# Mixture of experts, attention, mixture of experts: the first stage routes its tokens in four groups of tiles (4, 8, 8, 12) instead of three (12, 8, 12)

### What does this kernel compute?

```python
def _layernorm(x, axis=-1, eps=1e-05):
    m = jnp.mean(x, axis=axis, keepdims=True)
    v = jnp.var(x, axis=axis, keepdims=True)
    return (x - m) / jnp.sqrt(v + eps)

def _L0_ffn_ref(x, Wr, br, W1, b1, W2, b2):
    K = 2
    E = Wr.shape[-1]
    scores = jnp.einsum('bsd,de->bse', x, Wr) + br
    _, topk_idx = jax.lax.top_k(scores, K)
    indicator = jax.nn.one_hot(topk_idx, E, dtype=scores.dtype).sum(-2)
    neg_inf = jnp.asarray(-jnp.inf, scores.dtype)
    weights = jax.nn.softmax(jnp.where(indicator > 0, scores, neg_inf), axis=-1)
    out = jnp.zeros_like(x)
    for i in range(E):
        xi = x * indicator[..., i:i + 1]
        h = jax.nn.relu(jnp.einsum('bsd,dh->bsh', xi, W1[i]) + b1[i])
        yi = jnp.einsum('bsh,hd->bsd', h, W2[i]) + b2[i]
        out = out + yi * weights[..., i:i + 1]
    return out

x = x + 0.5 * _L0_ffn_ref(_layernorm(x), Wr, br, W1, b1, W2, b2)
x = x + _L0_attn_ref(_layernorm(x), Wq, Wk, Wv, Wo, qn_w, kn_w)   # 16 heads of 8
x = x + 0.5 * _L0_ffn_ref(_layernorm(x), Wr, br, W1, b1, W2, b2)
```

### What was edited?

The first stage has four groups, of 4, 8, 8 and 12 tiles. The first of them has no steps and no plan of its own: steps 0 to 4 again need the first 12 tiles, now groups one and two. VectorE applies four tiles' norms, ScalarE 28. VectorE works the norm's scales out three times (4, 8, 20 tiles) instead of twice. The placing of the last group moves beside step 0, and plan and assign of groups three and four go to steps 1, 2, 4 and 5. The exponentials of the gates, which ScalarE did ahead of the stage, come after steps 0 to 3. The padding of V, which GpSimd wrote, is written by ScalarE. TensorE runs four matmuls of 256 columns after the third group is placed, and three more once the second group's scatters have landed, whose results nobody reads.

```diff
-SIZES = ((12, 8, 12), (16, 8, 8))
+SIZES = ((4, 8, 8, 12), (16, 8, 8))
...
-GATES = {(1, 12): 5}
+GATES = {(0, 0): FIRST[0].ph, (0, 1): FIRST[1].ph, (0, 2): FIRST[2].ph, (0, 3): FIRST[3].ph, (1, 12): SECOND[2].ph}
...
-YOURS = 8
+DVE_NORM = (0, 1, 10, 11)
+ACT_NORM = tuple(t for t in range(TILES) if t not in DVE_NORM)
...
-    later = turns[0:2] + routers[0:2] + pick(1) + turns[2:4] + routers[2:3] + turns[4:5] + routers[3:5]
-    later += [("count", 1, 0), ("place", 1, None), ("plan", 0, None), ("assign", 0, None), *pick(2), ("count", 2, 0), ("place", 2, None)]
-    blocks = [routing(0), later]
...
+    A, B, C, last = FIRST
+    blocks = [turn(A.quads) + router(A.quads) + turn(B.quads[:1]) + pick(A.ph), places(A),
+              turn(B.quads[1:]) + router(B.quads), pick(B.ph), places(B), plan(B),
+              turn(C.quads) + router(C.quads) + pick(C.ph) + places(C),
+              turn(last.quads[:2]) + router(last.quads[:1]) + turn(last.quads[2:]) + router(last.quads[1:]) + pick(last.ph)]
...
-    beside = [[[("plan", 1, None), ("assign", 1, None)], [], [("plan", 2, None)], [("assign", 2, None)], [], [], [],
-               [("gates", 0, None), ("gates", 1, None)], [("gates", 2, None)]],
...
+    beside = [[places(last), plan(C)[:1], plan(C)[1:], [], plan(last)[:1], plan(last)[1:], [],
+               [("gates", 0, None), ("gates", 1, None)], [("gates", 2, None), ("gates", 3, None)]],
...
-            link(pool.memset(V[:, :, :, :, :], 0.0))
-            pool.memset(V[:, :, :, :, DH:DH + 1], 1.0).then_inc(consts, 1)
...
-            first = FIRST[0].tiles
-            look(0, first)
-            scales(0, first)
-            for t in range(YOURS):
-                dve.tensor_scalar(XN[:, t, 0:D], X[:, t, :], mv[:, t, 0:1], rout[:, t:t + 1],
-                                  ALU.subtract, ALU.mult).then_inc(xn_ready, 1)
-            look(first, TILES)
+            one, two = FIRST[0].tiles, FIRST[0].tiles + FIRST[1].tiles
+            look(0, one)
+            scales(0, one)
+            apply(t for t in DVE_NORM if t < one)
+            look(one, two)
+            scales(one, two)
             dve.wait_ge(consts, 4)
             dve.wait_ge(r_loaded, 16 * 2)
             aside(ROUTES, ROUTES.blocks[0], link)
-            scales(first, TILES)
+            apply(t for t in DVE_NORM if t >= one)
+            aside(ROUTES, ROUTES.blocks[1], link)
+            look(two, 16)
+            aside(ROUTES, ROUTES.blocks[2], link)
+            aside(ROUTES, ROUTES.blocks[3], link)
+            look(16, 22)
+            aside(ROUTES, ROUTES.blocks[4], link)
+            look(22, TILES)
+            scales(two, TILES)
+            aside(ROUTES, ROUTES.blocks[5], link)
             constants()
-            aside(ROUTES, ROUTES.blocks[1], link)
-            dve.wait_ge(xn_act, TILES - YOURS)
-            dve.wait_ge(consts, 5)
+            aside(ROUTES, ROUTES.blocks[6], link)
             dve.wait_ge(bias_t, 1)
             link(dve.tensor_copy(bias_cols[:, :], bank[7][:, 0:E * (HC + 1)]))
             place_biases(0)
+            aside(ROUTES, ROUTES.blocks[7], link)
+            dve.wait_ge(xn_act, len(ACT_NORM))
+            dve.wait_ge(padded, 2 * 2)
             experts(0)
...
+            act.wait_ge(consts, 1)
+            for b in range(2):
+                pads = V[:, b, :, :, :].rearrange("p c h v -> p (c h) v")
+                act.activation(pads[:, :, DH + 1:], zeros[:, 0, 0:VW - DH - 1].unsqueeze(1).to_broadcast([P, BT * HEADS, VW - DH - 1]),
+                               ACT.Copy).then_inc(padded, 1)
+                act.activation(pads[:, :, DH:DH + 1], zeros[:, 0, 0:1].unsqueeze(1).to_broadcast([P, BT * HEADS, 1]),
+                               ACT.Copy, bias=1.0).then_inc(padded, 1)
             act.wait_ge(scaled, 1)
-            apply(YOURS, FIRST[0].tiles)
-            for n in range(FIRST[0].tiles // 4):
-                empty_turn(n)
+            apply(0, 4)
+            empty_turn(0)
             act.wait_ge(scaled, 2)
+            apply(4, 12)
+            empty_turn(1)
+            empty_turn(2)
+            act.wait_ge(scaled, 3)
             apply(12, 20)
...
-            for G in FIRST:
-                gate(G)
             experts(0)
...
-            fills(ROUTES, ROUTES.blocks[1])
+            for block in ROUTES.blocks[5:8]:
+                fills(ROUTES, block)
             pe.wait_ge(w_copied, 1)
+            warm = w_rows[:, 0:2, :].rearrange("p a d -> p (a d)")
+            pe.wait_ge(routed, FIRST[2].ph + 1)
+            for _ in range(4):
+                pe.matmul(bank[6][:, 0:ST], ident[:, :], warm, start=True, stop=True)
+            pe.wait_ge(scattered[1], FIRST[1].scattered)
+            for _ in range(3):
+                pe.matmul(bank[6][:, 0:ST], ident[:, :], warm, start=True, stop=True)
             experts(0)
```

More of the change, by code:

```diff
@@ L17 @@
 TILES = BATCH * N // P
-SIZES = ((12, 8, 12), (16, 8, 8))
-GROUPS = len(SIZES[0])
+SIZES = ((4, 8, 8, 12), (16, 8, 8))
+GROUPS = max(len(sizes) for sizes in SIZES)
+PIECES = 3
 GT = max(max(sizes) for sizes in SIZES)
@@ L27 @@
 NST = FULL + E - 1
-ENDS = tuple(tuple(2 * sum(sizes[:g + 1]) * P // ST - (E - 1) for g in range(GROUPS - 1)) + (NST,) for sizes in SIZES)
+ENDS = tuple(tuple(max(0, 2 * sum(sizes[:g + 1]) * P // ST - (E - 1)) for g in range(len(sizes) - 1)) + (NST,)
+             for sizes in SIZES)
 LEVELS = ((8, 16), (16, 24))
@@ L38 @@
 PAD = 16
-SEGS = GROUPS * E
+SEGS = PIECES * E
 W2_AT = HID
@@ L57, in __init__ @@
     def __init__(self, f, g):
-        self.f, self.g, self.ph = f, g, GROUPS * f + g
+        self.f, self.g, self.ph = f, g, len(SIZES[0]) * f + g
         self.tiles = SIZES[f][g]
         self.start = sum(SIZES[f][:g])
-        self.final = g == GROUPS - 1
+        self.final = g == len(SIZES[f]) - 1
+        self.pieces = g + 1 - (len(SIZES[f]) - PIECES)
+        self.plan = PIECES * f + self.pieces
         self.first = ENDS[f][g - 1] if g else 0
@@ L71, in __init__ @@
         self.scattered = 16 * 2 * sum(SIZES[i][g] for i in range(f + 1))
-PHASES = [Group(f, g) for f in range(2) for g in range(GROUPS)]
-FIRST = PHASES[:GROUPS]
-SECOND = PHASES[GROUPS:]
+        self.at = self.start if f == 0 and g < 2 else 0
+STAGE = [[Group(f, g) for g in range(len(SIZES[f]))] for f in range(2)]
+FIRST, SECOND = STAGE
+PHASES = FIRST + SECOND
 def whole(f, t):
@@ L84, in whole @@
     if t < near:
-        return ENDS[f][1] + E
+        return ENDS[f][-2] + E
     if t < far:
-        return 2 * far * P // ST + E - 1 + max(0, FIRST[1].start + FIRST[1].tiles - far if f == 0 else 0)
+        return 2 * far * P // ST + E - 1 + max(0, STAGE[f][-1].start - far)
     return NST
@@ L340, in routes, with turn @@
 def routes():
-    q = FIRST[1].quads[0]
-    turns = [("r_turn", n, 0) for n in range(q, q + 5)]
-    routers = [("router", n, 0) for n in range(q, q + 5)]
-    later = turns[0:2] + routers[0:2] + pick(1) + turns[2:4] + routers[2:3] + turns[4:5] + routers[3:5]
-    later += [("count", 1, 0), ("place", 1, None), ("plan", 0, None), ("assign", 0, None), *pick(2), ("count", 2, 0), ("place", 2, None)]
-    blocks = [routing(0), later]
-    r = SECOND[2].quads[0]
-    beside = [[[("plan", 1, None), ("assign", 1, None)], [], [("plan", 2, None)], [("assign", 2, None)], [], [], [],
-               [("gates", 0, None), ("gates", 1, None)], [("gates", 2, None)]],
[L352 to L355, removed]
+    def turn(quads):
+        return [("r_turn", n, 0) for n in quads]
@@ new lines, in router, with places, plan @@
+    def router(quads):
+        return [("router", n, 0) for n in quads]
+    def places(G):
+        return [("count", G.ph, 0), ("place", G.ph, None)]
+    def plan(G):
+        return [("plan", G.ph, None), ("assign", G.ph, None)]
+    A, B, C, last = FIRST
[3 more added lines that the diff above has]
+              turn(last.quads[:2]) + router(last.quads[:1]) + turn(last.quads[2:]) + router(last.quads[1:]) + pick(last.ph)]
@@ new lines, in routes @@
+    ahead = len(blocks)
+    r = SECOND[2].quads[0]
+    beside = [[places(last), plan(C)[:1], plan(C)[1:], [], plan(last)[:1], plan(last)[1:], [],
+               [("gates", 0, None), ("gates", 1, None)], [("gates", 2, None), ("gates", 3, None)]],
+              [[("r_turn", r, 0)] + norm(7, "rnorm"), [("plan", SECOND[1].ph, None), ("router", r, 0)],
+               [("r_turn", r + 1, 0), ("assign", SECOND[1].ph, None)], [("router", r + 1, 0)], pick(SECOND[2].ph),
+               places(SECOND[2]), plan(SECOND[2])[:1], [], plan(SECOND[2])[1:], [],
+               [("gates", SECOND[0].ph, None), ("gates", SECOND[1].ph, None)], [], [], [], [("gates", SECOND[2].ph, None)]]]
@@ L359, in routes @@
         beside[1][29 + t // 3 if t < 16 else 35 + (t - 16) // 2].append(("close", t, None))
-    return blocks + beside[0] + beside[1], beside
+    return blocks + beside[0] + beside[1], beside, ahead
 PREFIX = Plan(first_batch(), lambda i, kind, n: 7)
@@ L365 @@
```

(77 more changed lines are left out.)

### Where does the old version spend its time?

One profiled execution on the slowest core, in us unless ns is written; L12 is line 12 of the kernel. 1 busy time (PEld: TensorE's weight loads), 2 busy tenths in 40 slices (PEclk: granted clock), 3 DMA queues, 4 the chain that ended last, 5 costly groups with the idle time before them and its releaser, 6 DMA issues.

```text
span 932.8 us, 16514 instructions
## 1 busy us (share of the span) xinstructions
PE 797.6 (86%) x5445; PEld 422.7 (45%) x5445; DVE 460.4 (49%) x1739; ACT 748.7 (80%) x1019; POOL 339.2 (36%) x405
## 2 busy tenths in 40 slices
PE   3629999988688988889889888999889879999992
PEld 3527888866521222222222222222212268888881
DVE  7576322465557385323655545434443457422463
ACT  1417888845489989999999999999999947888881
POOL 3677777535601120000210002100570424775552
PEclk9999999999889999999999999999999979999996
DMA  8423433312101000000000000005111012432424
GB/s 248 116 81 87 129 90 84 114 36 68 31 19 46 2 1 1 2 1 1 2 1 2 1 1 2 1 5 177 39 53 26 30 41 59 128 92 81 149 81 136
DMA packets 65098, 52.78 MB, mean 57 GB/s; under 512 B 7846, under 2 KB 58839, under 8 KB 65008
## 3 DMA queue, kind: packets, MB, share of 16 engines
q1 hardware_dynamic: 55920, 34.73, 13.5%
q0 software_dynamic: 9088, 16.94, 5.6%
HBM read 29.56 MB, written 23.90 MB: 57 GB/s over the span
## 4 chain that ended last, share of the span: by engine, by line
PE 52%; ACT 21%; DVE 13%; issue 10%; POOL 1%; DMA 1%; ACTq 0%; SPq 0%; POOLq 0%; DVEq 0%
ACT arena L1357 21%; PE psum L1429 13%; PE psum L1442 12%; PE psum L1532 10%; PE psum L1518 4%; PE psum L1461 3%; PE psum L1494 2%; PE psum L1408 2%; PE psum L1417 2%; PE psum L1472 1%; PE psum L1489 1%; DVE oT L1051 1%; DVE X L1004 1%; POOL chosen_y L777 1%; PE psum L1467 1%
## 5 line engine op out<-in xcount | busy, mean ns | idle before, releaser
L1357 ACT ACTIVATE arena<-psum 128x1024 f32<-128x1024 f32 x512 | 474.4, 1126 | 23.9 <-PE psum L1518 23.6
L1532 PE MATMUL psum<-arena,V 128*16 128x512 f32 x2048 | 270.5, 600 | 14.4 <-DVE oT L1051 13.8
L769 POOL DMA_INDIRECT sorted_x<-XN,dest x128 | 124.4, 972 | 147.0 <-DVE dest L932 109.2
L1330 ACT ACTIVATE arena<-psum,arena 128x256 f32<-128x256 f32 x312 | 138.4, 474 | 32.2 <-PE psum L1429 32.0
L1429 PE MATMUL psum<-arena 128*128 128x256 f32 x624 | 153.1, 390 | 1.6 <-ACT arena L1322 0.9
L1442 PE MATMUL psum<-arena 128*128 128x256 f32 x624 | 150.4, 384 | 0.0
L1518 PE MATMUL psum<-weights 32*128 32x512 f16 x1024 | 101.9, 388 | 43.9 <-ACT arena L1357 38.9
L777 POOL DMA_INDIRECT chosen_y<-own,y_at x108 | 105.8, 980 | 81.2 <-DVE own L1028 56.0
L1429 PEld LDWEIGHTS psum<-arena 128*128 128x128 f32 x624 | 115.7, 196 | 16.5 <-DVE arena L1021 2.3
L1442 PEld LDWEIGHTS psum<-arena 128*128 128x128 f32 x624 | 115.0, 194 | 13.9
L786 POOL TENSOR_TENSOR sq<-qk 128x256 f32<-128x256 f32 x32 | 19.8, 618 | 221.1 <-DVE V L1105 221.1
(11 more groups left out here) (174 smaller groups left out, 761.8 us busy)
## 6 DMA issues: line engine op xcount, KB each, us to landing
xs<-sorted_x SPq DMA_DIRECT2D x78, 130.0 KB, 2.2
weights<-chosen_y SPq DMA_DIRECT2D x5, 1024.0 KB, 5.3
weights<-in_L_ffn_W_dram SPq DMA_DIRECT2D x2, 2048.0 KB, 8.9
weights<-in_L_ffn_W_dram SPq DMA_DIRECT2D x16, 256.0 KB, 6.4
sorted_x<-zeros SPq DMA_DIRECT2D x23, 130.0 KB, 5.4
X<-in_L_attn_x_dram SPq DMA_DIRECT2D x8, 256.0 KB, 4.3
sorted_x<-XN,dest POOLq DMA_INDIRECT x128, 2.3
weights<-chosen_y SPq DMA_DIRECT2D x1, 2048.0 KB, 8.4
```

What stands on the lines that cost most here:

```text
L769: pool.indirect_dma_start(xs_dram, bass.IndirectOffsetOnAxis(ap=dest[:, k, i:i + 1], axis=0), XN[:, i, :], None).then_inc(scattered[G.g], 16)
L1330: act.activation(hid[:, N % 2, c, :], bank[c][:, 0:ST], ACT.Relu, bias=wbuf[:, N % 2, B1_AT + c:B1_AT + c + 1]).then_inc(relu_done, 1)
L1357: act.activation(probs[:, u % PSLOTS, :], psum[:, at:at + 2, :].rearrange("p b n -> p (b n)"), ACT.Exp, scale=UNSCALE).then_inc(exp_done, 1)
L1532: mm = pe.matmul(bank[6][32 * j:32 * j + VW, :], V[:, b % 2, c, 4 * g + j, :], probs[:, u % PSLOTS, j % 2 * 512:(j % 2 + 1) * 512], start= ...
```

### How fast was the old version?

| what | value |
|---|---|
| time, median of 3 runs | 937.12 us (935.63 to 937.48) |
| the profiled execution: its own time | 934.6 us |
| the profiled execution: span | 932.8 us |
| busy TensorE matmul / ScalarE / VectorE / GpSimd | 797.6 / 748.7 / 460.4 / 339.2 us |
| chain that ended last: TensorE / ScalarE / VectorE / issue | 52% / 21% / 13% / 10% |

### What was expected?

Bounds before and in the first expert stage's first steps: GpSimd's scatters, VectorE's selection and counting of the last group, and VectorE's planning. Earlier matmul, warming and spread planning summed 4 + 2 + 2 = 8 us: 929.5 us, range 923 to 935.5.

### Faster or slower?

New time over old: 0.9951, so close to no change.

With the change the kernel takes 932.88 us (median of 16 runs, 929.39 to 935.74), against 937.50 us before (16 runs, 934.64 to 939.63). The ratio is 0.9951, with a 95% interval of 0.9942 to 0.9961: 4.6 us, or 0.5%, faster. The profiled execution after took 932.62 us, close to its median. The one before took 934.6 us, which is 2.9 us under the median of its kernel, so the two spans (932.8 and 930.8 us) understate the gain, and the traces are compared stage by stage.

What follows compares the result with a forecast made beforehand.

Steps and rivals of the forecast that it cites:

- Earlier scatters, a later limit: Before the first expert stage: scatters near 21 us, load near 54, but VectorE holds the first matmul to 63; 4 us gained.
- the extra selection and count on VectorE: Ahead of the first expert stage: one more selection (3.4 us) and count on VectorE, last group's selection ending near 62 us.
- Warming: First eight matmuls of the first expert stage: warming TensorE takes up to 2 us more off their 3.75 us.
- Planning spread over more steps: Steps 0 to 5 of the first expert stage, limited by VectorE: 1 to 3 us gained, though the last placing joins.
- V's padding: GpSimd's padding of V moved off it: leaves an idle GpSimd, worth nothing.
- That the gain stays: After the first steps: steps are TensorE's at 3.9 us, GpSimd's results have slack, attention starts earlier by the same 8 us.

### Why was the prediction right, and where it was wrong?

The prediction was 929.5 us, 8 us faster, within 923 to 935.5 us; the kernel takes 932.88 us, 4.6 us faster. The direction and the range held. The sum was 4 us from an earlier first matmul, 2 us from warming TensorE with matmuls whose results nobody reads, and 2 us from spreading VectorE's planning of the later steps. The traces have 5.5, 1.5 and -2.3 us there: the first was larger, the second near, and the third had the wrong sign. That the sum still lies in the range is in part luck, as the surplus of the first makes up for some of what the third lost.

**The main cause of the gain.** The first expert matmul starts 5.5 us sooner, at 61.49 instead of 66.96 us, and it takes a pair of things to make it so: the first rows are scattered 8 us sooner, because a group of four tiles can be counted first, and the work that VectorE and ScalarE used to do between selecting the last group and the first matmul (the placing of the last group, the biases, the exponentials of the gates) is moved out of the way. Four groups with the old order behind them had their first rows loaded from 52.1 us instead of 60.4, and still started the first matmul at 66.81 (66.96 before): 938.21 us, ratio 1.0008. The new order with three groups started at 65.26, as TensorE waited for the load until 63.3, and had given the time back by step 4, where it waited for VectorE's assign of the second group, held up by the placing moved ahead of it: 938.74 us, ratio 1.0006. Both together, without the warming matmuls, started at 60.62 and took 934.18 us, ratio 0.9950, which is the ratio of the whole change, 0.9951.

**Earlier scatters, a later limit: right, but its size was not.** The first scatter was expected near 21 us and came at 19.54; the first load near 54, and it came at 52.35; the last selection was to end near 62 and ended at 59.5. That a first matmul near 58 would be allowed by the scatters and denied by VectorE was the point of that step, and the trace shows it: the matmul came at 61.49, expected 63, so this term was 5.5 us and not 4. What was sized wrong is the price of the extra selection and count on VectorE, which was to put the last selection's end off to 62. It ended at 59.5, against 59.8 before, because the planning of the first steps, which before ended right ahead of it at 56.4, was now over at 40.5. By the Trainium skill (DMA: Bandwidth & Descriptors, Anatomy of one DMA — SWDGE (gpsimd) path), a GpSimd transfer has a fixed cost of about 2 us that is mostly the receipt of the last write. The trace agrees: these scatters took 2.4 us from issue to landing (median of 128), and the load behind the last one of the second group, issued at 49.02, is issued at 52.35.

**What the order is worth.** The prediction priced the selection and the placing, and left out the biases (0.5 us on VectorE) and, behind them, ScalarE's exponentials and copy of weights, which all stood in the way of the first matmul. The chain that ended last before has them in a row, behind the placing:

```profile
64.26 0.21 DVE bias_cols L1294
64.84 0.21 ACT e L1310
65.76 1.07 ACT arena L1322
66.96 3.75 PE psum L1429 x8
```

Putting biases and exponentials aside, with the placing still ahead of the stage and without warming, brought the first matmul 1.7 us forward and the last step 2.6 us, against four groups in the old order (ratio 0.9977 against 1.0008). That is a part of the gain that the sum of the prediction did not name.

**Warming: near in the trace, not resolved by the times.** The prediction allowed up to 2 us and priced only what it saves. The first eight matmuls took 1.89 us instead of 3.75, and the lead grew from 5.5 us at the first matmul to 7.0 at the next step's copy of weights, so 1.5 us. But the warming matmuls also hold the start up: taking them out let the stage start 0.9 us sooner. Net they were worth 0.9 us at the next step's copy and 2.2 us at the last step in the traces; the ratios, 0.9950 without and 0.9951 with them, show no difference, within some 2 us.

**Planning spread over more steps: wrong.** The prediction said that VectorE's planning "holds TensorE from 78.5 to 90.11" before and that spreading it would give 1 to 3 us. It held TensorE for 1.5 us. The profile's chain of waits had left TensorE's row at 78.5 and followed VectorE, because only VectorE's work explained the next wait; in the timeline TensorE does two more steps in between, at 80.46 and 84.35. There was nothing like 11 us to win. Nor did spreading win the 1.5: in two kernels of four groups with the placing ahead of the stage, one with each plan whole beside one step and one with it spread, TensorE's wait for VectorE only moved from step 5 (1.49 us) to step 7 (1.44 us), and the second kernel's lead over the first, 2.4 us at step 2, was 2.3 us at step 8. In its place the change brought a wait of its own: the placing of the last group stands ahead of the plan and assign of group three, these end at 76.1 us instead of 73.6, and with a stage that runs 7 us ahead TensorE has to wait 2.0 us at step 4 for the rows of step 5, the first of group three. The lead over before fell from 7.0 us at step 4 to 4.7 us at step 5. With group three planned before the last group is placed the wait was gone, steps 4 and 5 were 3.9 us apart again; the kernel as a whole was not measurably faster for it (933.81 us, ratio 0.9946), and its profiled execution, 1.2 us behind the change by step 4, lost 1.6 us more after step 8, most of it where TensorE ran at the lower clock for longer (eight matmuls took 3.41 us instead of 2.36).

**V's padding: right.** GpSimd had waited 19 us for the first places before; 4.0 us of padding less on it still left it waiting, 15.3 us. The kernel of four groups with the old order had this padding on ScalarE too, and took 938.21 us.

**That the gain stays.** It was assumed that the lead behind the first steps would go through the stage undiminished, and it did: 4.9 us at step 8, 5.0 at the last step, 5.1 at attention's first exponential, 4.6 in the medians.

What stays open: how much of the 4.5 us that the placing beside step 0 gives at the first matmul lasts to the end (0.5 us by the traces, 2.5 by the ratios, whose intervals overlap); what the warming is worth in time; what V's padding on ScalarE and the new split of the norm are worth by themselves, as they were only run together with the four groups; and whether early biases and late exponentials would help with three groups if the placing stayed ahead of the stage.

### What carries over to other kernels?

When data arrives sooner, look at once for what the consumer does just ahead of using it, on every engine: here an 8 us earlier load was worth nothing (ratio 1.0008) until the biases and the exponentials behind it had been moved (0.9977), more once the placing had been too (0.9950), and the move was worth nothing without the load (1.0006). A jump in the chain that ended last isn't idle time of the engine that the chain left; before pricing a stall, read that engine's own timeline across the gap and take the idle time that is given there in brackets. And a producer that is moved beside the consumer's steps must stand behind whatever the next steps need, or the lead that it bought is given back a few steps later.

### What was not expected of the hardware?

The page's granted clock read 1.00 in every window from 0 to 80 us of all these traces, while the same eight matmuls of the first layer took 3.75 us (before), 3.62 (without warming) and 1.89 (with it). In this stretch the clock's level is to be read from the durations of like matmuls, not from the page's row; further on, near 200 us, the row and the durations agree (0.50 to 0.57, and 2.36 to 3.41 us for eight, which take 1.73 in the same view at other steps). The Trainium skill (TensorE: Matmul & The Clock Gate, Seeing it yourself) says that recorded clock events have been seen to be unreliable and should be cross-checked. The traces here agree.

Executions of the same code from attention's first exponential to the end took 679.9 us in the trace of before and 682.9 to 685.4 us in the six others. The change leaves that part's work as it was. A single pair of spans can't judge a change of 5 us that is made in the first 60 us, while the marks inside the stage do, and so do the medians of many runs.
